# Graph attention on one core: a compare between two mask instructions, and the negative masks first

**Trace summary.** How to read it: one execution, slowest core, us unless ns; L and a number is a source line. 1 busy time by engine, 2 the same in 40 slices (tenths; PEclk the granted TensorE clock), 3 DMA queues, 4 the chain that set the end, 5 groups by cost and what they waited for, 6 DMA issues and landing times.

```text
span 685.1 us, 21228 instructions
## 1 busy us (share of the span) xinstructions
PE 576.9 (84%) x8675; PEld 561.5 (82%) x8675; DVE 614.0 (90%) x1014; ACT 562.3 (82%) x1016; POOL 80.8 (12%) x60
## 2 busy tenths in 40 slices
PE   3978236899979969996999789996999699997991
PEld 3856136899978969996999789996999699997991
DVE  3587799798897999999999999999999999999984
ACT  1466799677778996999699988998799889989862
POOL 2647587000000000000000000000000000000000
PEclk9988657899999989998999989998999899999996
DMA  7885322343444444544654445444554535101000
GB/s 262 220 287 149 130 61 63 113 143 105 138 136 146 146 139 149 170 140 126 187 160 126 149 133 162 141 134 148 178 162 124 157 115 183 67 11 57 9 2 32
DMA packets 51789, 90.11 MB, mean 132 GB/s; under 512 B 2000, under 2 KB 14800, under 8 KB 51696
## 3 DMA queue, kind: packets, MB, share of 16 engines
q1 hardware_dynamic: 47472, 84.48, 40.2%
q10 hardware_dynamic: 4224, 4.19, 1.7%
HBM read 84.41 MB, written 4.26 MB: 129 GB/s over the span
## 4 chain that ended last, share of the span: by engine, by line
issue 84%; DVE 7%; PE 3%; DMA 3%; POOL 1%; ACT 1%; SPq 0%; POOLq 0%; DVEq 0%
DVE store_parts L777 3%; PE acc L405 2%; DMA adj_in<-in_adj 2%; POOL store_parts L320 1%; DMA bits<-in_x 1%; DVE bits L627 1%; DVE adj_by L586 1%; PE tb L379 1%; DVE wmax L728 1%; DVE mask L709 0%; ACT y L484 0%; DVE mask L597 0%; ACT y L512 0%; SPq L215 0%; PE acc L388 0%
## 5 line engine op out<-in xcount | busy, mean ns | idle before, releaser
L366 PE MATMUL acc<-store_parts,bits 128*128 128x130 f16 x8192 | 502.7, 224 | 40.6 <-issue 25.3
L366 PEld LDWEIGHTS acc<-store_parts,bits 128*128 128x128 fp8e4 x8192 | 495.5, 99 | 45.0 <-issue 44.2
L454 ACT ACTIVATE sgn<-slb,slr 128x512 int8<-128x512 f32 x698 | 443.2, 724 | 10.2 <-DVE bits L630 6.4
L627 DVE SCALAR_TENSOR_TENSOR bits<-sgn,mask 128x1024 uint32<-128x1024 uint32 x128 | 158.1, 1235 | 19.9 <-ACT sgn L454 13.4
L614 DVE TENSOR_SCALAR sgn<-slb,nsr 128x512 uint8<-128x512 f32 x262 | 113.9, 480 | 0.3
L586 DVE TENSOR_SCALAR adj_by<-adj_in 128x2048 fp8e4<-128x2048 int32 x64 | 90.2, 1410 | 6.5 <-DMA adj_in<-in_adj 6.5
L630 DVE TENSOR_SCALAR bits<-bits 128x1024 uint32<-128x1024 uint32 x128 | 91.0, 711 | 4.4
L469 ACT ACTIVATE scratch<-acc,cn 128x130 f32<-128x130 f32 x128 | 46.7, 367 | 38.2 <-PE acc L366 38.2
L304 POOL TENSOR_TENSOR rstd<-var,half 128x4 f32<-128x4 f32 x8 | 9.2, 1156 | 552.5 <-DVE var L683 552.5
L340 PE MATMUL tb<-ident,adj_by 128*128 128x128 f32 x224 | 36.9, 291 | 29.9 <-issue 23.7
L340 PEld LDWEIGHTS tb<-ident,adj_by 128*128 128x128 f32 x224 | 25.5, 150 | 30.9 <-issue 30.9
(11 more groups left out here) (72 smaller groups left out, 202.2 us busy)
## 6 DMA issues: line engine op xcount, KB each, us to landing
adj_in<-in_adj SPq DMA_DIRECT2D x64, 1024.0 KB, 6.1
slb<-sl_rows SPq DMA_DIRECT2D x32, 256.0 KB, 6.4
bits<-in_x SPq DMA_DIRECT2D x8, 512.0 KB, 9.9
xin<-in_x SPq DMA_DIRECT2D x8, 512.0 KB, 3.5
out<-y ACTq DMA_DIRECT2D x8, 512.0 KB, 4.8
wext<-in_L_gnn_W SPq DMA_DIRECT2D x1, 256.0 KB, 2.8
mask<-in_L_gnn_a_l SPq DMA_DIRECT2D x1, 128.0 KB, 4.5
mask<-in_L_gnn_a_r SPq DMA_DIRECT2D x1, 128.0 KB, 6.1
```

Of the source, the lines that this page charges most:

```text
L366: last = nc.tensor.matmul(acc[:, bank, col:col + PW], by[i][:, q, b, s, :], parts[:, QB * k + q, b, h, i, :], start=first, stop=final, ski ...
L454: last = nc.scalar.activation(to[:, q, b, :], slb[:, h, :], ACT.Sign, bias=slr[:, QB * k + q, b, H + h:H + h + 1])
L627: nc.vector.scalar_tensor_tensor(out=pairs[k][1], in0=sgn[:, k, :], scalar=FLIP, in1=m, op0=ALU.bitwise_xor, op1=ALU.bitwise_and).then_inc ...
```

**Timings so far.**

| what | before |
|---|---|
| median of 3 runs | 686.31 us (686.22 to 686.87) |
| profiled execution: its time; its span | 686.94 us; 685.1 us |
| granted TensorE clock, mean | 0.924 |
| busy, share of the span: VectorE (DVE) | 614.0 us, 90% |
| busy: TensorE matmul (PE) | 576.9 us, 84% |
| busy: ScalarE (ACT) | 562.3 us, 82% |
| busy: GpSimd (POOL) | 80.8 us, 12% |

**Computes.**

```python
mask = A + jnp.eye(n, dtype=A.dtype) > 0
Wh = (H @ W).reshape(n, N_HEADS, D_K)
sl = jnp.einsum('nhd,hd->nh', Wh, a_l)
sr = jnp.einsum('nhd,hd->nh', Wh, a_r)
e = jax.nn.leaky_relu(sl[:, :, None] + sr.T[None, :, :], negative_slope=0.2)
e = jnp.where(mask[:, None, :], e, -jnp.inf)
alpha = jnp.nan_to_num(jax.nn.softmax(e, axis=2), nan=0.0)
out = jax.nn.elu(jnp.einsum('nhm,mhd->nhd', alpha, Wh).reshape(n, OUT_DIM))
x = _layernorm(x + out)
```

**Patch.** VectorE's step "pair" of a quarter is split into `signs` (L627) and `positive` (L630). In the steady part VectorE now begins a quarter with `signs`, does its compares for the next quarter, then `positive`; the casts and copies for the next block come behind that. A single compare ahead of the steady part fills the first slot. TensorE waits for the negative masks, multiplies 32 tiles with them, then waits for the positive masks and multiplies the other 32. ScalarE's slot of `sgn` is free after `signs` already. Over a block `SHARE` gives ScalarE 99 compares where it had 95.

```diff
-    SHARE = ((7, 6, 6, 6), (6, 6, 6, 6), (6, 6, 6, 5), (6, 5, 6, 6))
-    SHARE_LAST = ((6, 6, 5, 5), (5, 5, 6, 5), (5, 5, 4, 5), (5, 5, 5, 5))
+    SHARE = ((7, 6, 7, 6), (7, 7, 6, 6), (6, 6, 6, 6), (6, 6, 6, 5))
+    SHARE_LAST = ((7, 6, 6, 5), (5, 5, 6, 5), (5, 5, 4, 5), (5, 5, 5, 5))
...
-                    pe.wait_ge(pair_ready, NQ * u + (k + 1))
+                    pe.wait_ge(signs_ready, NQ * u + (k + 1))
...
-                    for s in range(SUB):
-                        for q in range(QB):
-                            for b in range(SUB):
-                                for i in range(2):
-                                    bank, col = sums(h, s, i)
+                    for i in (1, 0):
+                        if i == 0:
+                            pe.wait_ge(pair_ready, NQ * u + (k + 1))
+                            pe.sem_inc(quarter_begun, 1)
+                        for s in range(SUB):
+                            bank, col = sums(h, s, i)
+                            for q in range(QB):
+                                for b in range(SUB):
...
-                act.wait_ge(pair_ready, g - (NQ - 1))
+                act.wait_ge(signs_ready, g - (NQ - 1))
...
-            def pair(c, h, k):
+            def signs(c, h, k):
...
-                dve.wait_ge(signs_ready, g + 1)
+
+            def positive(c, h, k):
+
+                dve.wait_ge(signs_ready, NQ * (H * c + h) + k + 1)
                 nc.vector.tensor_scalar(pairs[k][0], pairs[k][1], FLIP, 2, ALU.bitwise_and,
                                         ALU.logical_shift_right).then_inc(pair_ready, 1)
...
-                    compare(c, h, k)
+                    if h == 0 and k == 0 and not isinstance(c, int):
+                        add_own(c)
+                    signs(c, h, k)
+                    if (h, k) != (H - 1, NQ - 1):
+                        compare(c, h + (k + 1) // NQ, (k + 1) % NQ)
+                    elif not isinstance(c, int) or c < NB - 1:
+                        compare(c + 1, 0, 0)
+                    positive(c, h, k)
...
                         take_mask(c, NB - 1)
+                        if isinstance(c, int):
+                            add_own(c)
                     elif k % 2 == 1 and prep:
                         take_mask(c + 1, t - 1)
-                    if h == 0 and k == (1 if isinstance(c, int) else 0):
-                        add_own(c)
-                    pair(c, h, k)
...
+            compare(0, H // 2, 0)
             for h in range(H // 2, H):
                 unit(0, h, True)
```

More of the change, by code:

```diff
@@ L436, in compare_block @@
                 if h >= 1 and q % QB == 0:
-                    act.wait_ge(pair_ready, NQ * (h - 1) + k + 1)
+                    act.wait_ge(signs_ready, NQ * (h - 1) + k + 1)
                 to = sgn[:, k, :].bitcast(I8).rearrange("p (q b n) -> p q b n", q=QB, b=SUB)
@@ L628, in pair @@
                                                op0=ALU.bitwise_xor, op1=ALU.bitwise_and).then_inc(signs_ready, 1)
-                dve.wait_ge(signs_ready, g + 1)
+            def positive(c, h, k):
+                dve.wait_ge(signs_ready, NQ * (H * c + h) + k + 1)
                 nc.vector.tensor_scalar(pairs[k][0], pairs[k][1], FLIP, 2, ALU.bitwise_and,
                                         ALU.logical_shift_right).then_inc(pair_ready, 1)
+            def pair(c, h, k):
+                signs(c, h, k)
+                positive(c, h, k)
             def add_sums(c, h):
```

**Predicted.** VectorE and TensorE were taken to set the loop's pace together, with TensorE binding after the change. 4 us from before the first jump back and 1 us from the loop: 686.3 - 5 = 681.3 us, range 676.5 to 686.0.

**Effect.** Change in run time: +0.97%.

| | before | after |
|---|---|---|
| median | 686.59 us (686.22 to 687.33, 4 runs) | 693.37 us (691.19 to 695.33, 4 runs) |
| ratio after / before | | 1.0097, 95% interval 1.0061 to 1.0132 |
| profiled execution: its time; its span | 686.94 us; 685.1 us | 691.19 us; 689.4 us |
| from TensorE's products of the third quarter to the end | 572.8 us | 580.0 us |

The kernel became slower by about 6.8 us. The preparation does the same work in both, but in the profiled execution of after it ran 2.9 us ahead (TensorE's products of the third of the 128 quarters began at 109.36 us, not at 112.29). So the last row of the table counts from there: 685.1 - 112.29 and 689.4 - 109.36. Its difference, 7.2 us, agrees with the medians.

A forecast was written before the change was run, and what follows sets the result against it.

The forecast's parts named there:

- its rival: TensorE's even-quarter transposes await the late cast, plus a second wait: 0.08 us in each of 112 quarters, near 691 us; chance 0.12.
- that stretch: Before the first jump back, where VectorE leads and TensorE waits 6.0 us for it: 4 us to gain.
- the loop: Loop over row blocks, hanging on TensorE: only a fraction of a microsecond a block comes back, 1 us counted.
- The cost of the jump back in its own program: TensorE's five stops of about 6 us before a block's first transpose, read as its own jump cost, untouched.
- VectorE sheds 2 to 3 us a block.: Per loop block, four compares of 0.48 us leave VectorE and a bubble is filled: 2 to 3 us less.

**Why the prediction was wrong.**

The prediction was 681.3 us, faster; the measured time is 693.4 us, slower. The main cause of the loss is the place of VectorE's cast of the next adjacency piece, behind both mask instructions: put back in front, with all the rest of the change kept, the kernel took 674.7 us; moved behind the masks in a kernel that had only TensorE's new order, it raised 675.8 to 693.6 us.

- **"The transposes of an even quarter now wait for a cast that stands behind both mask instructions."** The prediction named this as its rival, priced it together with TensorE's second wait at 0.08 us in each of 112 quarters, 9 us, gave it 12%, and put it at nothing in its own sum. This is the step that failed: the cast's place cost about 18 us, twice that price. In the block looked at the lead of the cast over its transposes shrinks from 6.9 us at quarter 2 to 0.65 us at quarter 6. At quarter 8 VectorE waits for ScalarE (2.16 us), the cast comes behind that wait and behind 2.5 us of masks and compares, and the transposes start 1.9 us late; before the change the cast ended 2.9 us ahead of them there. In all they waited 16.3 us for the cast. Before, the one wait of 6.3 us that the profile puts down to it is a stop at the jump back: the cast that those transposes needed had ended 8.4 us earlier. The cause is not the normalisation that makes ScalarE late there: moved two quarters later, it took the wait with it, and the time stayed at 693.8 us. That the rival's 691 us lies near the measured time is in part luck, since the gain from TensorE's new order, which neither sum had, made up for half of the loss.
- **"I count 4 us from that stretch and 1 us from the loop."** The stretch ahead of the first jump back gave 2.4 us: from TensorE's third quarter to its transposes of quarter 14 in the first loop block it took 123.6 us and not 126.1. Its waits for masks there fell from 6.0 to 1.7 us, but 5.1 us of waits for the cast stood in their place. From there to the end the kernel lost 9.7 us, where 1 us was to be gained.
- **"The cost of the jump back in its own program, which the change does not touch."** Wrong in a second way. TensorE stands still for about 6 us there before and after, but in the changed kernel much of that is not the jump's own: one 1 MB load of adjacency, which the end of the cast releases, moves while TensorE stands there. With that load alone held back until the block's first quarter was done, and the cast still late, the changed kernel took 675.8 us. The stretch over the jump, from the transposes of quarter 14 to those of quarter 2 of the next block, took 20.1 us then, 24.5 us in the changed kernel and 23.9 us before. So the loop blocks had room to gain that the forecast denied them. The cast's place decides when that load runs: with the cast put back in front the stretch took 23.0 us, and with TensorE's new order alone it took 21.9 us with the cast early and 24.2 us with it late. The Trainium skill, page "Runtime: NRT & Kernel Launch", section "Instruction fetch mechanics", says that code comes in blocks of 16 KiB through a DMA queue and that a taken branch out of the blocks at hand waits for a fetch. The trace agrees: 82 instruction packets of 1.34 MB in all, 16 KB each, and a stall at each of the five jumps back.
- **"VectorE sheds 2 to 3 us a block."** That was sized rightly, 19 us of busy time in all eight blocks, but its waits for ScalarE grew from 13.4 to 42.3 us. The new split is no loss by itself: with the former split the changed kernel took 699.0 us.
- **A term that was missing:** the new order makes the products themselves quicker, 7.42 us for two quarters and not 7.54; two quarters with their transposes take 7.70 and not 7.82 us. Over 64 such pairs that is about 8 us. TensorE's order alone brought the kernel before from 685.3 to 675.8 us. In the loop, though, that run's gain lies over the jump (21.9 us a block and not 23.9, with stops of 4.1 us and not 5.9); elsewhere longer waits for masks (20.6 us in all and not 14.8) ate up what the quicker products gave. The second wait in each quarter cost nothing that can be seen: no trace lists a wait for the positive masks.

In the loop the two effects do not add up: early cast and late load each bring the changed kernel to about 675 us, the first mostly between quarters 2 and 8 (2.2 us a block, and 1.6 us over the jump), the second wholly over the jump (4.4 us). Both together were not tried, nor the delayed load in the kernel before; so it stays open how much of the 4.4 us undoes the late cast's harm, and how much the kernel before could have had as well. That the load lengthens the halt at the jump is shown by the run that only delays it; that it does so by holding up the instructions is read from the times of a few packets. Of the 4.4 us about 2.4 lie in the halt: from TensorE's stop to the last 111 products it took 8.3 us, mean of five jumps, and 5.9 us with the load delayed, mean of the four jumps with a second stop. The other 1.9 us lie in those 111 products, 8.5 and 6.5 us, which ran longer at the lower granted clock.

**What to carry to other kernels.**

When an instruction is put ahead on an engine, ask what it pushes back: here a 1.38 us cast that two others wait for, the transposes and a load, went behind a wait that it had stood in front of. Work that other engines wait for belongs ahead of an engine's own waits, above all when that work does not need what the engine waits for. And an idle time that the profile calls "issue" need not be a fixed cost: look at what the DMA queues move while it lasts.

**What the runs showed of the hardware.**

- The order of products matters with the same shapes and the same number: eight in a row into one accumulator went at 7.42 us for 128, alternating between two accumulators at 7.54. The cause is open.
- In the seven kernels with the new order TensorE stopped at each jump back for 2.5 to 3.2 us (once for 4.8), and at 33 of their 35 jumps a second time, exactly 17 products later, for 0.4 to 4.5 us. The kernel before stopped once at each, for 5.7 to 6.3 us.
- Behind the stops the granted clock falls to the lower of its two levels, 1.2 GHz, for some microseconds: it was 0.50 from 250 to 253 us of the changed kernel, right behind a second stop of 4.5 us. In the block shown the stretch behind the second stall had a mean of 0.78 in the changed kernel and 0.95 with the load delayed (columns: stretch and its us; busy PE, PEld, DVE, ACT, POOL; PE clock, DMA share, GB/s; the changed kernel first):

```profile
323.80:331.70 7.90, 7.88 (x111) 7.88 (x112) 7.76 (x14) 5.95 (x11) 0.00 (x0) 0.78 0.64 203
```

```profile
321.20:327.80 6.60, 6.58 (x111) 6.59 (x112) 6.50 (x13) 6.09 (x10) 0.00 (x0) 0.95 0.23 50
```

So the same 111 products cost 1.3 us more behind the longer stop. In this block the kernel with the load delayed had paid a part earlier: its clock had fallen behind the first stop already (0.56 from 318.1 to 321.2 us), and the 17 products there took 2.05 us and not 1.13.
